# Turning batch two's tiles with DMA transposes instead of TensorE, and reordering VectorE's work around an output group

## The diff under test

Batch two's tiles are no longer turned by TensorE and copied by ScalarE: SyncE issues one DMA transpose a tile, from `xntok` straight into `xT`, counted on the semaphores `turned`. The turns are placed among SyncE's reloads and residual loads, and those from the second group on also wait for the outputs that last read the destination slot. VectorE's order in a group changes: the copy of the ranks' bank and `soft_out` come before the column steps and the normalisations, the first two `out_tile` also, and the last two stand between and behind the normalisations. In the first group the statistics of tiles 2 and 3 come behind the copy of the ranks' bank. Batch one is still turned by TensorE.

```diff
--- before.py
+++ after.py
@@ -27,6 +27,7 @@
 SIM_BUFS = 12
 FACTORS = ((0, 4), (4, 6), (6, 8), (8, 10), (10, 12), (12, 16))
 NF = len(FACTORS)
+TURN_FROM = (16, 0)
 VAR_MIN = 1e-5 * 1e-12 / D / (1.0 - 1e-12 / D)
 
 
@@ -168,6 +169,7 @@
     xn_full = [sem(f"xn_full{i}") for i in range(2)]
     tb_full = [sem(f"tb_full{i}") for i in range(2)]
     tb_free = [sem(f"tb_free{i}") for i in range(2)]
+    turned = [sem(f"turned{i}") for i in range(2)]
     s_full = [sem(f"s_full{i}") for i in range(4)]
     s_free = [sem(f"s_free{i}") for i in range(4)]
     acc_zero = sem("acc_zero")
@@ -194,11 +196,24 @@
     def slot_of(b, g):
         return xT[(4 * b + g) % 5]
 
+    def by_dma(b, i):
+        return i >= TURN_FROM[b]
+
     def tb_use(b, i):
-        return 10 * b + i // 2 + 1
+        return (TURN_FROM[0] // 2 + 2) * b + i // 2 + 1
 
     def spread_use(b, k):
-        return 10 * b + 8 + k // 2 + 1
+        return (TURN_FROM[0] // 2 + 2) * b + TURN_FROM[b] // 2 + k // 2 + 1
+
+    def turn_count(b, i):
+        before = (16 - TURN_FROM[0]) // 2 if b else 0
+        return 16 * (before + (i - TURN_FROM[b]) // 2 + 1)
+
+    def xntok_read(e, b, i):
+        if by_dma(b, i):
+            e.wait_ge(turned[i % 2], turn_count(b, i))
+        else:
+            e.wait_ge(tb_full[i % 2], tb_use(b, i))
 
     def freed_before(e, key):
         bank, _, prev = R[key]
@@ -228,6 +243,15 @@
     def sync_program(e):
         def tile_in(b, i, slot):
             e.dma_start(out=slots[slot], in_=x[b, i * 128:(i + 1) * 128, :]).then_inc(x_full[slot], 16)
+
+        def turn(b, i):
+            e.wait_ge(xn_full[b], i + 1)
+            if b == 1 and i >= 4:
+                e.wait_ge(out_done, 8 * (i // 4))
+            s_ = i % 4
+            dst = slot_of(b, i // 4)[:, :].rearrange("p (c f) -> p c f", c=8)
+            e.dma_start_transpose(out=dst[:, :, s_ * 128:(s_ + 1) * 128],
+                                  in_=xntok[i % 2][:, :]).then_inc(turned[i % 2], 16)
 
         def residual(n):
             if n < 4:
@@ -254,14 +278,19 @@
                 else:
                     e.wait_ge(bn_done[1], 4 * g + j - 2 + 1)
                 tile_in(1, 4 * g + j, j % 2)
-            for j in range(4):
-                if j < 2:
-                    e.wait_ge(bn_done[1], 4 * g + j + 2 + 1)
-                else:
-                    e.wait_ge(xn_full[1], 4 * g + j - 2 + 1)
+            for j in range(2):
+                e.wait_ge(bn_done[1], 4 * g + j + 2 + 1)
                 tile_in(1, 4 * g + j, j % 2)
-            for n in range(4 * g + 4, 4 * g + 8):
-                residual(n)
+            for j in range(2):
+                e.wait_ge(xn_full[1], 4 * g + j + 1)
+                tile_in(1, 4 * g + j + 2, j % 2)
+                turn(1, 4 * g + j)
+            residual(4 * g + 4)
+            residual(4 * g + 5)
+            turn(1, 4 * g + 2)
+            turn(1, 4 * g + 3)
+            residual(4 * g + 6)
+            residual(4 * g + 7)
         for n in range(20, 32):
             residual(n)
         for h in range(2):
@@ -303,9 +332,12 @@
                 if b == 0:
                     if i in ROW_AT:
                         r_rows(0, ROW_AT.index(i))
-                    if i < 15:
+                    if i < 15 and not by_dma(0, i + 1):
                         transposes(0, i + 1)
-                e.wait_ge(tb_free[i % 2], tb_use(b, i))
+                if by_dma(b, i):
+                    e.wait_ge(turned[i % 2], turn_count(b, i))
+                else:
+                    e.wait_ge(tb_free[i % 2], tb_use(b, i))
                 own, s_ = slot_of(b, g), i % 4
                 for k in range(g + 1):
                     key = ("sim", b, i, k)
@@ -407,9 +439,6 @@
             first = [(i, h) for i in (4 * t, 4 * t + 1) for h in range(2)]
             for i, h in first:
                 out_tokens(b, t, i, h)
-            if b == 0:
-                transposes(1, 4 * t)
-                transposes(1, 4 * t + 1)
             e.wait_ge(qc_done[0], 4 * b + t + 1)
             e.wait_ge(qc_done[1], 4 * b + t + 1)
             for i, h in first:
@@ -423,8 +452,6 @@
                     out_tokens(b, t, i, h)
                     out_ranks(b, t, i, h)
                     out_counters(b, t, i, h, range(DC))
-                    if b == 0 and h == 0:
-                        transposes(1, i)
             if b == 0:
                 r_rows(1, t)
 
@@ -604,7 +631,7 @@
             slot = j % 2
             e.wait_ge(x_full[slot], loads_before(i, True))
             e.wait_ge(stat_done[1], i // 4 + 1)
-            e.wait_ge(tb_full[i % 2], tb_use(1, i - 2) if i >= 2 else tb_use(0, 14 + i))
+            xntok_read(e, *((1, i - 2) if i >= 2 else (0, 14 + i)))
             e.tensor_scalar(out=xntok[i % 2][:, :], in0=slots[slot], scalar1=nr[1][:, i:i + 1],
                             scalar2=biasn[1][:, i:i + 1], op0=MUL, op1=ADD).then_inc(xn_full[1], 1)
 
@@ -692,20 +719,29 @@
                 for q in range(4):
                     soft_in(b, t, q)
                 if b == 0:
-                    for i in range(4 * t, 4 * t + 4):
-                        stats(1, i, i % 2, loads_before(i, False))
+                    stats(1, 4 * t, 0, loads_before(4 * t, False))
+                    stats(1, 4 * t + 1, 1, loads_before(4 * t + 1, False))
+                    if t > 0:
+                        stats(1, 4 * t + 2, 0, loads_before(4 * t + 2, False))
+                        stats(1, 4 * t + 3, 1, loads_before(4 * t + 3, False))
+                e.wait_ge(q_full[0], 4 * b + t + 1)
+                e.tensor_copy(qT[:, 0:512], qbank[0][:, :]).then_inc(qc_done[0], 1)
+                if b == 0 and t == 0:
+                    stats(1, 2, 0, loads_before(2, False))
+                    stats(1, 3, 1, loads_before(3, False))
+                for q in range(4):
+                    soft_out(b, t, q)
+                out_tile(b, 4 * t)
+                out_tile(b, 4 * t + 1)
+                if b == 0:
                     column_math(t)
                     normalise(4 * t)
                     normalise(4 * t + 1)
-                e.wait_ge(q_full[0], 4 * b + t + 1)
-                e.tensor_copy(qT[:, 0:512], qbank[0][:, :]).then_inc(qc_done[0], 1)
-                for q in range(4):
-                    soft_out(b, t, q)
+                out_tile(b, 4 * t + 2)
                 if b == 0:
                     normalise(4 * t + 2)
                     normalise(4 * t + 3)
-                for i in range(4 * t, 4 * t + 4):
-                    out_tile(b, i)
+                out_tile(b, 4 * t + 3)
 
     def scalar_program(e):
         def transposed(b, i):
@@ -737,7 +773,7 @@
         def normalise(i):
             e.wait_ge(stat_done[0], next(n for n, (j0, j1) in enumerate(SCALES) if i < j1) + 1)
             if i >= 2:
-                e.wait_ge(tb_full[i % 2], tb_use(0, i - 2))
+                xntok_read(e, 0, i - 2)
             e.activation(out=xntok[i % 2][:, :], in_=slots[i % 12], func=AFT.Identity,
                          scale=nr[0][:, i:i + 1], bias=biasn[0][:, i:i + 1]).then_inc(xn_full[0], 1)
 
@@ -873,8 +909,6 @@
                 if 4 * b + t < 7:
                     gelu_table()
                 if b == 0:
-                    for i in range(4 * t, 4 * t + 4):
-                        transposed(1, i)
                     r_copy(1, t)
 
     def gpsimd_program(e):
```

## The program it belongs to

```python
xn = layernorm(x)                                   # x: 16 x 2048 x 1024, f32
# attention-like branch
normed = xn * rsqrt(max(sum(xn * xn), 1e-12))
sim = einsum('bnd,bmd->bnm', normed, normed)        # 2048 x 2048 for each sequence
counter = softplus(sum(relu(sim), -1) @ W1 + b1)    # 1 -> 1024
a = concat([xn, counter]) @ W2                      # 2048 -> 1024
# low-rank feed-forward branch
h = gelu((xn @ U1) @ V1 + fb1)                      # 1024 -> 256 -> 4096
f = (h @ U2) @ V2 + b2                              # 4096 -> 256 -> 1024
out = x + a + f
```

## The kernel as it stood

| what | before |
|---|---|
| median of 3 runs | 670.09 us (669.96 to 670.94) |
| the profiled execution's own time | 671.25 us |
| its span, slowest core | 669.7 us (cores: 665.1 to 669.7) |
| TensorE matmul busy | 643.8 us, 96% of the span |
| VectorE / ScalarE busy | 313.7 us (47%) / 382.2 us (57%) |
| GpSimd busy | 188.9 us (28%) |
| granted TensorE clock, mean of a core | 0.994 to 0.997 |
| chain that ended last, by engine | PE 91%, DVE 3%, DMA 2%, issue 2%, ACT 1% |
| TensorE's turning of blocks (L280), both batches | 256 matmuls, 21.1 us busy |

### Its profile

How to read it: one execution, slowest core, us unless ns; L and a number is a source line. 1 busy time by engine, 2 the same in 40 slices (tenths; PEclk the granted TensorE clock), 3 DMA queues, 4 the chain that set the end, 5 groups by cost and what they waited for, 6 DMA issues and landing times.

```text
span 669.7 us, 10601 instructions; the slowest of 8 cores (665.1 to 669.7 us)
## 1 busy us (share of the span) xinstructions
PE 643.8 (96%) x3280; PEld 307.5 (46%) x3280; DVE 313.7 (47%) x673; ACT 382.2 (57%) x550; POOL 188.9 (28%) x170
## 2 busy tenths in 40 slices
PE   1899999969999999999999999999999999999998
PEld 1555544434444444444445544444444444444443
DVE  4875474772664285437434434553270335126131
ACT  4889647770578178537822344578157617815750
POOL 1047994002300510240034667100330050033001
PEclk9999999979999999999999999999999999999999
DMA  8847999143541445155234000000340051034003
GB/s 245 293 57 112 187 218 175 43 155 126 188 128 63 173 151 178 40 184 188 96 100 151 1 1 2 0 1 1 98 155 1 14 201 38 1 95 157 1 7 120
DMA packets 25269, 69.42 MB, mean 104 GB/s; under 512 B 2688, under 2 KB 7808, under 8 KB 25216
## 3 DMA queue, kind: packets, MB, share of 16 engines
q1 hardware_dynamic: 12384, 43.02, 19.8%
q0 software_dynamic: 12688, 25.69, 15.9%
q10 hardware_dynamic: 144, 0.03, 0.0%
HBM read 61.40 MB, written 16.78 MB: 117 GB/s over the span
## 4 chain that ended last, share of the span: by engine, by line
PE 91%; DVE 3%; DMA 2%; issue 2%; ACT 1%; DVEq 0%; SPq 0%; ACTq 0%
PE s L317 17%; PE s L400 17%; PE s L346 16%; PE s L386 15%; PE q L354 15%; PE s L393 4%; PE s L329 4%; DMA stage<-x 2%; PE tb L280 2%; DVE stage L591 1%; PE q L293 1%; PE tb L338 1%; DVE bnout L476 1%; DVE bnout L477 0%; ACT xT L715 0%
## 5 line engine op out<-in xcount | busy, mean ns | idle before, releaser
L867 ACT ACTIVATE hb<-s,fb1c 128x512 bf16<-128x512 f32 x256 | 172.3, 688 | 99.3 <-PE s L346 99.3
L354 PE MATMUL q<-hb,u2sb 128*128 128x512 bf16 x512 | 148.5, 379 | 0.0
L346 PE MATMUL s<-pT,v1sb 128*128 128x512 bf16 x512 | 148.4, 379 | 0.0
L317 PE MATMUL s<-xT 128*128 128x512 bf16 (+3 forms) x640 | 121.5, 350 | 1.2 <-ACT xT L715 0.8
L400 PE MATMUL s<-w2sb,cf 128*128 128x512 bf16 x512 | 117.1, 379 | 0.0
L386 PE MATMUL s<-w2sb,xT 128*128 128x512 bf16 x512 | 117.0, 379 | 0.0
L972 POOL DMA_DIRECT2D out<-stage x31 | 17.8, 573 | 347.4 <-DVE stage L617 344.2
L617 DVE TENSOR_TENSOR stage<-s,stage 128x512 f32<-128x512 f32 x64 | 42.0, 687 | 127.1 <-PE s L400 127.1
L963 POOL TENSOR_TENSOR stage<-stage,b2b 128x1024 f32<-128x1024 f32 x32 | 75.4, 2360 | 59.4 <-DMA stage<-x 43.4
L317 PEld LDWEIGHTS s<-xT 128*128 128x128 bf16 x640 | 60.1, 99 | 58.6 <-issue 2.0
L900 POOL TENSOR_TENSOR cf<-cf,scaled 128x512 f32<-128x512 f32 (+2 forms) x72 | 79.4, 1120 | 25.8 <-ACT scaled L759 25.1
(11 more groups left out here) (74 smaller groups left out, 459.9 us busy)
## 6 DMA issues: line engine op xcount, KB each, us to landing
stage<-x SPq DMA_DIRECT2D x80, 512.0 KB, 4.2
out<-stage POOLq DMA_DIRECT2D x31, 512.0 KB, 3.2
w2sb<-W POOLq DMA_DIRECT2D x8, 512.0 KB, 24.2
v1sb<-V POOLq DMA_DIRECT2D x4, 512.0 KB, 6.1
u2sb<-U POOLq DMA_DIRECT2D x4, 512.0 KB, 13.3
b2b<-b SPq DMA_DIRECT2D x1, 512.0 KB, 10.8
u1sb<-U POOLq DMA_DIRECT2D x1, 512.0 KB, 5.9
v2sb<-V POOLq DMA_DIRECT2D x1, 512.0 KB, 26.3
```

Of the source, the lines that this page charges most:

```text
L317: ins = e.matmul(sbank[bank][:, 0:w], own[:, dc * 512 + s_ * 128:dc * 512 + (s_ + 1) * 128], other[:, dc * 512:dc * 512 + w], start=(dc == ...
L346: ins = e.matmul(sbank[bank][:, :], v1sb[:, rc * 4096 + fc * 128:rc * 4096 + (fc + 1) * 128], pT[t][:, rc * 512:(rc + 1) * 512], start=(rc ...
L354: ins = e.matmul(qbank[rc][:, :], u2sb[:, fc * 256 + rc * 128:fc * 256 + (rc + 1) * 128], hbf[fc % 4][:, :], start=(fc == 0), stop=(fc == 31))
L867: e.activation(out=hbf[fc % 4][:, :], in_=sbank[bank][:, :], func=AFT.Gelu_apprx_tanh, bias=fb1c[:, fc:fc + 1]).then_inc(s_free[bank], 1)
```

## Expected

TensorE, busy for 96% of the span, was taken to bound the kernel. Removing 5.4, 9.0 and 0.9 us, 15.3 us together, gave 654.8 us; 2.2 us of new waits made it 657 us, range 653.5 to 671 us.

## Measured

The edit hardly moved the run time (+0.29%).

The changed kernel takes 672.48 us (median of 13 runs), against 670.18 us for the kernel before beside it. The ratio is 1.0029, with a 95% interval of 1.0020 to 1.0038: slower by 0.3%.

A forecast was written before the change was run, and what follows sets the result against it.

The forecast's parts named there:

- what the change removes: TensorE's turning in all four groups plus the first group's idle time and low clock: 15.3 us, to 654.8 us.
- each group's turning: In each later group TensorE turns sixteen blocks and twice eight, 1.79 us removed; three such groups make 5.4 us.
- the wait and low clock before the first group's rank matmuls: First group, idle start to first counters: about 10.8 us, of which only 1.73 us of ranks stays; 9.0 us removed.
- the step that failed: Group ends: last normalisation ends about at the group's end, TensorE waits 0 to 2 us a group, 2.2 us in all.
- A turn: One tile's turn, behind each group's first outputs: no row prices it, taken as 2 to 3 us.
- Reloads: Behind each group's normalisations: 4.2 us to landing, sharing SyncE's queue with the turns.
- The column steps: VectorE, now behind each group's first outputs: 5.3 us, within TensorE's about 16 us to the group's end.
- The half clock: Granted clock of 0.50 to 0.57 at the first group's blocks and ranks, its loss counted within the 9.0 us removed.
- the stated rival: Group ends: turns of 7 us or more, two in sequence, some 8 us late each, about 686 us; slower result 0.14.

## Afterwards

### Why the prediction was wrong

**The main cause.** The change takes some 14 us of matmuls, idle time and low clock off TensorE's path, and puts an estimated 16.6 us back at the four group ends of the slowest core (11.7 us idle and some 4.9 us of low clock), because each group's last output tile, which empties a PSUM bank that TensorE needs next, stands in VectorE's program behind two normalisations that wait for DMA transposes. With only that tile moved ahead of them the kernel took 657.55 us in place of 672.48 us, and the waits at the first three group ends were gone. The chain behind those normalisations has several links in a row. With its other long link cut, GpSimd's add of b2 (2.36 us), it took 659.7 us although the order stayed; with the wait for the transposes alone taken out, 666.85 us.

**Right in the main: what the change removes.** The prediction gave 1.79 us for each group's turning and 9.0 us for the wait and low clock before the first group's rank matmuls, 15.3 us in all, to 654.8 us. With the last tile moved, 657.55 us came out, 2.8 us above that sum, with 1.95 us of waiting at the start of batch two; by the spans some 13.9 us were removed. With VectorE's old order and DMA transposes the saving was 5.8 us, where the four groups' turning is worth 1.79 us each, 7.2 us; there the old wait before the ranks stayed, 6.26 us in place of 5.50 us.

**Wrong: the step that failed.** The prediction said that the last normalisation ends "about at the group's end, and TensorE waits for a bank for 0 to 2 us a group", and put down 2.2 us in all. The wait and its place were named rightly; the size was wrong. In the first group of the slowest core the last normalisation ended 2.6 us after TensorE had run dry (at 167.61 us, against 164.98 us). The wait was 2.2 to 3.4 us a group, 11.7 us in all, and the low clock cost some 4.9 us more. Four terms were missing or too small:

- A turn, the DMA transpose of one tile, was guessed at 2 to 3 us. It lands after 5.7 us in the median (3.5 to 7.2), and its issue holds SyncE's queue for 1.24 us or more; the second turn of a group waits behind the first one's issue and a reload's.
- Reloads were put down at the median of 4.2 us. Next to the turns, the four loads issued between 157 and 165 us land after 6.2 us in the median. With four buffers for the normalised tiles in place of two, so that the third and fourth wait for their reload alone, VectorE waited 2.02 and 2.76 us for those reloads in the first group, and the kernel took 666.85 us.
- The column steps, small steps on four or eight columns, were put down at 5.3 us, their length in the old place. In the new one they take 7.3 us: the first of them takes 2.52 us in place of 0.17 us, because GpSimd's 2.36 us add runs just then. With that add cut to eight columns the step took 0.16 us and the kernel 659.7 us. By the Trainium skill, SBUF — State Buffer, Who interferes with whom, a `tensor_scalar` may take the port pair that VectorE shares with GpSimd, and whoever comes second is blocked until the first ends; this trace agrees that the two exclude each other, the step ending with the add; which came first it leaves open, as VectorE's step is recorded 0.14 us before GpSimd's add.
- The half clock. Behind the first wait the granted clock was 0.50, the lower level. The sum counted the clock that the old wait had cost as a gain, and none for the new waits. In the same execution core 1, which waited 8.4 us at the group ends and kept a clock of 1.00, had a span of 661.6 us; core 0, with 11.7 us and three falls of the clock, had 671.5 us and set the time.

**Right in kind, not in size: the stated rival.** The prediction's way to a slower kernel was turns of 7 us, two one after the other, and a group end 8 us late each time, 686 us. Two turns one after the other it was, with 5.7 us for one in the median and an end 2.2 to 3.4 us late before the clock. The chance given to a slower result was 0.14, and the range's upper end of 671 us was too low.

By the Trainium skill, Advanced Engine Details and Errata, X-Bar Transpose (TRN2), such transposes are as fast as regular DMAs. For a 256 KB turn here that does not hold: it lands after 5.7 us, against 5.0 us for a 512 KB load in the same trace, and takes some 1.8 us of all 16 DMA engines (worked out below), where the same bytes at the rate of the SyncE queue's transfers in the kernel before (43.02 MB in 0.198 x 669.7 = 132.6 us) would take 0.8 us. The measurement decides.

### What to carry to other kernels

Work taken off the bounding engine is only won if what replaces it does not stand in front of that engine's next release in another engine's program: look for the instruction that frees a bank, and keep every wait for a transfer behind it. When a sequence of small steps is moved, read what the neighbours do at the new place, not only its length at the old one. And where an engine at full clock would come to wait at a new place, count the low clock behind the wait as well as the wait, and do it for the core that waits longest, as that one sets the time.

### What the runs showed of the hardware

- A DMA transpose of a 128x1024 bf16 tile between two SBUF tensors lands after 5.2 to 5.7 us in the median, whichever order VectorE has (with four buffers 5.4 us from two of them, 6.6 us from the other two). It is made of many small packets: queue q1 of the kernel before, then of the kernel after (packets, MB, share of 16 engines):

```profile
q1 hardware_dynamic: 12384, 43.02, 19.8%
```
```profile
q1 hardware_dynamic: 29280, 47.22, 24.1%
```

  The 16 turns add 16,896 packets and 4.20 MB, so 1,056 packets of some 250 bytes each. The share grows by 0.241 x 671.5 - 0.198 x 669.7 = 29.2 us, 1.8 us of all 16 DMA engines for one turn, if the loads' own packets took as long as before. How the rest of its 5.7 us divides was not separated.
- Waits of TensorE of 0.84 to 1.32 us left the granted clock of the stretch around them at 1.00, and behind those of 3.38 and 2.68 us it fell. In between the length of the wait alone does not decide: behind 2.22 us (core 0) and 2.45 us (core 1) the stretch stayed at 1.00, behind 2.18 us (core 4) and, with four buffers, behind 2.08 us it was 0.89. So removing part of a wait gave back more than its own length: with GpSimd's add cut to eight columns 11.7 us of waiting became 3.4 us, and the time fell by 12.8 us, from 672.48 to 659.7 us.
- A VectorE step on 128x4 values took 2.52 us in place of 0.17 us beside GpSimd's 2.36 us add, and 0.16 us once that add was cut to eight columns.
